# Attention over 4,096 positions: row maxima at two per step, each between larger pieces of TensorE work, and sums taken out in two parts

**Profile.** How to read it: one execution, slowest core, us unless ns; L and a number is a source line. 1 busy time by engine, 2 the same in 40 slices (tenths; PEclk the granted TensorE clock), 3 DMA queues, 4 the chain that set the end, 5 groups by cost and what they waited for, 6 DMA issues and landing times. The chain is left out here.

```text
span 5763.9 us, 142150 instructions
## 1 busy us (share of the span) xinstructions
PE 4820.0 (84%) x59202; PEld 1864.7 (32%) x59202; DVE 4318.3 (75%) x8855; ACT 2423.0 (42%) x2691; POOL 1816.3 (32%) x2236
## 2 busy tenths in 40 slices
PE   0006999999889998888999999899999988998888
PEld 0001333333333333332333333333333335664433
DVE  8997677777678778877777777667777717887898
ACT  0000555555444454444555555455555554552111
POOL 0006666666211111111666666666630000000000
PEclk9996999999999999999999999999999998888999
DMA  9901000000022222222000000000000000000000
GB/s 364 388 8 28 5 5 5 5 8 10 18 58 67 69 68 66 67 72 62 5 5 5 7 6 10 21 5 5 5 8 4 4 14 1 0 0 10 16 16 17
DMA packets 139309, 221.73 MB, mean 38 GB/s; under 512 B 82984, under 2 KB 109360, under 8 KB 130096
## 3 DMA queue, kind: packets, MB, share of 16 engines
q0 software_dynamic: 73872, 68.61, 4.7%
q1 hardware_dynamic: 59024, 78.09, 4.4%
q10 hardware_dynamic: 5904, 67.44, 2.8%
HBM read 111.79 MB, written 76.87 MB: 33 GB/s over the span
## 5 line engine op out<-in xcount | busy, mean ns | idle before, releaser
L363 DVE TENSOR_REDUCE mx<-M 128x1 f32<-128x512 f32 x4096 | 2649.8, 685 | 913.3 <-PE M L86 888.7
L241 ACT ACTIVATE probs<-S 128x1024 f32<-128x1024 f32 x2048 | 2037.9, 1022 | 2031.9 <-PE S L86 2013.0
L86 PE MATMUL M<-k_stack,q_stack 96*32 96x512 f16 x16384 | 1560.8, 389 | 267.5 <-DVE mx L363 123.7
L86 PE MATMUL S<-q_stack,k_stack 97*32 97x512 f16 x16384 | 1250.8, 380 | 13.7 <-PEq L1606 5.7
L298 PE MATMUL O<-probs,v 128*32 128x512 f32 x8192 | 1077.6, 594 | 0.5 <-ACT o_sums L233 0.3
L955 POOL DMA_INDIRECT gval<-in_edge_values,gidx x1024 | 969.4, 947 | 342.9 <-issue 342.9
L306 PE MATMUL O<-probs,ones 128*32 128x512 f32 x8192 | 1075.6, 593 | 0.0
L86 PEld LDWEIGHTS M<-k_stack,q_stack 96*32 96x32 f16 x16384 | 433.8, 94 | 1477.9 <-DVE mx L363 1084.7
L86 PEld LDWEIGHTS S<-q_stack,k_stack 97*32 97x32 f16 x16384 | 463.1, 97 | 763.5 <-issue 515.9
L789 POOL DMA_INDIRECT slot_table<-ev,idx x640 | 622.9, 973 | 239.8 <-issue 239.8
L306 PEld LDWEIGHTS O<-probs,ones 128*32 128x32 f32 x8192 | 264.1, 110 | 437.6 <-issue 327.4
(11 more groups left out here) (180 smaller groups left out, 3225.3 us busy)
## 6 DMA issues: line engine op xcount, KB each, us to landing
slot_table<-edge_zero ACTq DMA_DIRECT2D x32, 2048.0 KB, 15.8
edge_rc<-in_edges SPq DMA_DIRECT2D x32, 1024.0 KB, 11.8
list<-slot_table POOLq DMA_DIRECT2D x128, 256.0 KB, 3.3
slots<-slot_table POOLq DMA_DIRECT2D x128, 256.0 KB, 3.3
gval<-in_edge_values,gidx POOLq DMA_INDIRECT x1024
k_stack<-stage SPq DMA_DIRECT2D x384, 32.0 KB
q_stack<-stage SPq DMA_DIRECT2D x384, 32.0 KB
slot_table<-ev,idx POOLq DMA_INDIRECT x640
```

What stands on the lines that cost most here:

```text
L86: last = pe.matmul(out[r:r + D, :], stationary[:, r:r + D], moving, **flags)
L241: act.activation(t["probs"][:, (g * self.STEPS + s) % PROBS, :], t["S"][:, s % 2, :], ACT.Exp, scale=SCALE) \
L363: dve.reduce_max(t["mx8"][:, row, kc:kc + 1], bank, AX.X).then_inc(self.m_taken, 1)
```

**Timings so far.**

| | before |
|---|---|
| median of 3 runs | 5759.35 us (5758.21 to 5768.15) |
| profiled execution, its own time | 5765.72 us |
| span of its profile | 5763.9 us |
| TensorE matmul (PE) busy | 4820.0 us, 84% |
| VectorE (DVE) busy | 4318.3 us, 75% |
| ScalarE (ACT) busy | 2423.0 us, 42% |
| GpSimd (POOL) busy | 1816.3 us, 32% |
| mean granted TensorE clock | 0.97 |

**Reference program.**

```python
x_norm = _group_norm(x, norm_w, norm_b)                # x: (4, 128, 64, 64)
qkv = jnp.einsum('oc,bchw->bohw', qkv_w, x_norm) + qkv_b[None, :, None, None]
q, k, v = jnp.split(qkv, 3, axis=1)
...
attn = jnp.einsum('bhid,bhjd->bhij', q, k) * scale     # 4 heads of 32, 4096 x 4096 each
attn = jax.nn.softmax(attn, axis=-1)
out = jnp.einsum('bhij,bhjd->bhid', attn, v)
...
out = jnp.einsum('oc,bchw->bohw', proj_w, out) + proj_b[None, :, None, None]
return x + out
```

**Patch.** The plan gives each step of a turn two maxima instead of nine in four steps, and numbers them five steps ahead, so that the first ten of a chunk are made in the last five steps of the turn two before its own (for the first turns, ahead of them); the row item comes directly after the last maximum, in step 58 instead of step 60. In the turns that lead into a new image the same rate holds. The weighted sums move from the odd to the even step, and each step is now scores, maximum, sums of one kind, maximum. The partial maxima `mx8` have two buffers. ScalarE takes the weighted sums and the sums of weights out of O in two halves, each behind its own semaphore, one step apart. The normalised input `xn` has three buffers instead of two and is made three steps ahead instead of five.

```diff
@@ -96,7 +96,8 @@
     STEPS = KT * 2
     BANKS = 2
     TURNS = B * NCH
-    XN, STAGES, QS = 2, 2, 3
+    XN, STAGES, QS = 3, 2, 3
+    AHEAD = 5
     SPREAD = 3 * HEADS * 16
 
     def __init__(self, nc, ctx, t):
@@ -106,7 +107,8 @@
         self.nc, self.t = nc, t
         self.xn_ready = sem("xn_ready")
         self.s_ready, self.p_ready = sem("s_ready"), sem("p_ready")
-        self.o_added, self.o_out, self.o_taken = sem("o_added"), sem("o_out"), sem("o_taken")
+        self.o_summed, self.o_added = sem("o_summed"), sem("o_added")
+        self.o_out, self.o_taken = sem("o_out"), sem("o_taken")
         self.m_ready, self.m_taken = sem("m_ready"), sem("m_taken")
         self.mx_final, self.mrow_out, self.mrow_in = sem("mx_final"), sem("mrow_out"), sem("mrow_in")
         self.recip_own, self.high_own = sem("recip_own"), sem("high_own")
@@ -128,20 +130,19 @@
             if b + 1 < NCH:
                 first.append([("k", b + 1), ("v", b + 1)])
         first.append([("row", 0)])
+        first.append([("max", 1, n) for n in range(2 * self.AHEAD)])
         self.number([sum(first, [])])
         for g in range(self.TURNS):
             steps = [[] for _ in range(self.STEPS)]
             b, c = g // NCH, g % NCH
-            late = c == NCH - 1 and b + 1 < B
-            if g + 1 < self.TURNS:
-                n = 0
-                for s in range(self.STEPS):
-                    upto = 16 * max(0, s - 2) // 7 if late else (s + 1) * 9 // 4
-                    while n < min(upto, 128):
-                        steps[s].append(("max", g + 1, n))
-                        n += 1
-                assert n == 128
-                steps[60].append(("row", g + 1))
+            for s in range(self.STEPS):
+                ahead = s + self.AHEAD
+                chunk = g + 1 + ahead // self.STEPS
+                if chunk < self.TURNS:
+                    n = ahead % self.STEPS * 2
+                    steps[s] += [("max", chunk, n), ("max", chunk, n + 1)]
+                    if n + 2 == 2 * self.STEPS:
+                        steps[s].append(("row", chunk))
             if g > 0:
                 steps[30].append(("proj", g - 1))
             if g + 2 < self.TURNS:
@@ -150,7 +151,7 @@
                 for i in range(2):
                     steps[10 + 8 * i].append(("k", (b + 1) * NCH + i))
                     steps[12 + 8 * i].append(("v", (b + 1) * NCH + i))
-            if late:
+            if c == NCH - 1 and b + 1 < B:
                 for i in range(2, NCH):
                     steps[8 * (i - 1) - 1].append(("k", (b + 1) * NCH + i))
                     steps[8 * (i - 1) + 4].append(("v", (b + 1) * NCH + i))
@@ -227,10 +228,14 @@
                 self.done_xn += 1
 
         def take_sums(g):
-            act.wait_ge(self.o_added, (g + 1) * KT)
+            act.wait_ge(self.o_summed, (g + 1) * KT)
             if g > 0:
                 act.wait_ge(self.o_taken, g)
-            act.activation(t["os"][:, :, :], t["O"][:, :, :], ACT.Identity).then_inc(self.o_out, 1)
+            act.activation(t["os"][:, 0, :], t["O"][:, 0, :], ACT.Identity).then_inc(self.o_out, 1)
+
+        def take_weights(g):
+            act.wait_ge(self.o_added, (g + 1) * KT)
+            act.activation(t["os"][:, 1, :], t["O"][:, 1, :], ACT.Identity).then_inc(self.o_out, 1)
 
         for g in turns:
             for s in range(self.STEPS):
@@ -242,11 +247,14 @@
                    .then_inc(self.p_ready, 1)
                 if s == 1 and g > 0:
                     take_sums(g - 1)
-                while self.done_xn < self.xn_before(g + 1, min(s + 5, self.STEPS - 1)):
+                if s == 2 and g > 0:
+                    take_weights(g - 1)
+                while self.done_xn < self.xn_before(g + 1, min(s + 3, self.STEPS - 1)):
                     self.normalise_xn(act, self.done_xn)
                     self.done_xn += 1
         if end:
             take_sums(self.TURNS - 1)
+            take_weights(self.TURNS - 1)
 
     def tensor(self, pe, turns, start, end):
         t = self.t
@@ -290,18 +298,21 @@
             g, kt = kt_all // KT, kt_all % KT
             block = g // NCH * NCH + kt // QT
             if kt == 0 and g > 0:
-                pe.wait_ge(self.o_out, g)
+                pe.wait_ge(self.o_out, 2 * g - 1)
             if kt % QT == 0 and g % NCH == 0:
                 pe.wait_ge(self.m_taken, self.index["v", block] + 1)
             pe.wait_ge(self.p_ready, kt_all * 2 + 2)
             for h in range(HEADS):
-                pe.matmul(O[h * D:(h + 1) * D, 0, :], v[:, self.key_block(block) * QT + kt % QT, h * D:(h + 1) * D],
+                last = pe.matmul(O[h * D:(h + 1) * D, 0, :], v[:, self.key_block(block) * QT + kt % QT, h * D:(h + 1) * D],
                           probs[:, (kt_all * 2 + h // 2) % PROBS, h % 2 * CH:(h % 2 + 1) * CH],
                           start=(kt == 0), stop=(kt == KT - 1))
+            last.then_inc(self.o_summed, 1)
 
         def weight_sums(kt_all):
 
-            kt = kt_all % KT
+            g, kt = kt_all // KT, kt_all % KT
+            if kt == 0 and g > 0:
+                pe.wait_ge(self.o_out, 2 * g)
             for h in range(HEADS):
                 last = pe.matmul(O[h * D:(h + 1) * D, 1, :], t["ones"][:, :],
                                  probs[:, (kt_all * 2 + h // 2) % PROBS, h % 2 * CH:(h % 2 + 1) * CH],
@@ -327,11 +338,10 @@
                 todo = list(self.plan[g + 1][s])
                 if todo:
                     item(*todo.pop(0))
+                if hp == 0 and step > 0:
+                    weighted_sums(step // 2 - 1)
                 if hp == 1 and step > 1:
-                    weighted_sums((step - 3) // 2)
-                    if todo:
-                        item(*todo.pop(0))
-                    weight_sums((step - 3) // 2)
+                    weight_sums(step // 2 - 1)
                 for n, what in todo:
                     item(n, what)
         if end:
@@ -352,15 +362,15 @@
             if kind == "row":
 
                 dve.wait_ge(self.m_taken, n)
-                dve.reduce_max(t["mx"][:, :], t["mx8"][:, :, :], AX.X).then_inc(self.mx_final, 1)
+                dve.reduce_max(t["mx"][:, :], t["mx8"][:, block % 2, :, :], AX.X).then_inc(self.mx_final, 1)
                 if block > 0:
                     dve.wait_ge(self.mrow_in, block * 16)
             dve.wait_ge(self.m_ready, n + 1)
             if kind == "max":
                 kc, row = what[2] // 16, what[2] % 16
-                if what[2] == 0 and block > 0:
-                    dve.wait_ge(self.mx_final, block)
-                dve.reduce_max(t["mx8"][:, row, kc:kc + 1], bank, AX.X).then_inc(self.m_taken, 1)
+                if what[2] == 0 and block > 1:
+                    dve.wait_ge(self.mx_final, block - 1)
+                dve.reduce_max(t["mx8"][:, block % 2, row, kc:kc + 1], bank, AX.X).then_inc(self.m_taken, 1)
             if kind == "row":
                 dve.tensor_scalar(t["mrow"][:, :], bank[0:HEADS * QT, 0:128], -1.0 / MROW, None, ALU.mult) \
                    .then_inc(self.m_taken, 1)
@@ -387,7 +397,7 @@
 
         def reciprocals(n, g):
             if n == 0:
-                dve.wait_ge(self.o_out, g + 1)
+                dve.wait_ge(self.o_out, 2 * g + 2)
             last = dve.reciprocal(t["os"][:, 1, n * W:(n + 1) * W], t["os"][:, 1, n * W:(n + 1) * W])
             if n == self.RECIPS - 1:
                 last.then_inc(self.recip_own, 1)
@@ -1582,7 +1592,7 @@
                 "xn": sb("x_norm", [128, Attention.XN, CH], F32, l0),
                 "o_t": sb("o_t", [128, CH], F32, l0),
                 "os": sb("o_sums", [128, 2, CH], F32, l0),
-                "mx8": sb("mx8", [128, HEADS * QT, NCH], F32, l0),
+                "mx8": sb("mx8", [128, 2, HEADS * QT, NCH], F32, l0),
                 "mx": sb("mx", [128, HEADS * QT], F32, l0),
                 "mrow": sb("mrow", [HEADS * QT, 128], F16, l0),
                 "wqk": sb("w_qk", [128, 2 * C], F32, l0),
```

**Estimate beforehand.** The prediction took TensorE to bound the attention turns. Savings of 160 us in 23 turns and 80 us in 8, with perhaps 10 more from halved sums, led to 5510 us, range 5425 to 5595 us in 8 of 10 cases.

**Outcome.** The edit saved 4.4% of the run time.

| | before | after |
|---|---|---|
| median | 5760.03 us (5758.21 to 5768.15) | 5498.15 us (5493.83 to 5522.73) |
| ratio to before | | 0.9556, 95% interval 0.953 to 0.9581 |
| profiled execution, its own time | 5765.72 us | 5522.73 us |
| span of its profile | 5763.9 us | 5520.8 us |
| PE busy / DVE busy / ACT busy | 84% / 75% / 42% | 85% / 79% / 45% |

The changed kernel is 262 us faster by the medians, 243 us between the profiled executions. Its six runs spread with the granted clock: 5493.83 to 5501.81 us at 0.962 to 0.964, 5518.99 and 5522.73 us (the profiled one) at 0.958 and 0.959. The timeline of the changed kernel, which answers to the earlier trace rows: two steps in the first image's turns, without the weight loads (start, length, engine, line, tiles, count, [idle before, releaser]).

A forecast was written before the change was run, and what follows sets the result against it.

The forecast's parts named there:

- a wait that each pair of steps had: Attention turns, pair of steps: TensorE idle 0.32 us before a maximum held by VectorE; this wait should go.
- A pair of steps with four maxima: Attention turns: such a pair without the wait takes 3.79 - 0.32 = 3.47 us, a turn of 32 pairs 111 us.
- 118 us for a regular turn: Turns without table maxima beside: 118 us instead of 125, 7 us saved in each.
- the row product: Directly behind a turn's last maximum: adds an estimated 1.3 us, since it waits for VectorE twice.
- the 6 us "which stay": In each turn: queries, projection, reciprocals and keys take some 6 us, unchanged by the edit.
- The turns with table maxima beside: Eight turns, 132.5 us each before: 10 us saved in each, 80 us together.
- 240 had been forecast for all 31: Whole kernel: 160 us saved over 23 turns plus 80 us over 8 turns with table maxima beside.
- The split: Taking the sums out in halves: may save 10 us more over the kernel.
- The slower way: Attention: denser TensorE work lowers the granted clock to 0.90; turn 130 us, kernel about 5900; slower by over 0.2%: chance 0.05.

**Why the prediction was right in total and wrong in several of its terms.**

**The main cause.** The forecast saw TensorE as the engine that is short in the attention turns, and its loss in a wait that each pair of steps had: three maxima without sums between them go through two banks, and the third stands until VectorE has reduced the first. That is what the change removes. A pair of steps with four maxima goes from 3.79 to 3.46 us, 3.47 was forecast. With the old order of the sums put back into the changed kernel the pair took 3.79 us again, a regular turn (one without VectorE's table maxima beside, and not leading into a new image) 125.9 instead of 115.4 us, and the kernel 5816 us, more than the 5760 us of before; with the new order alone in the kernel before (and the buffers of normalised input that it needs) it took 5527 us, 233 of the 262 us. The order of TensorE's work carries the gain. In a regular turn the even rate and the five steps ahead add to it only where the order holds: without it the turn is 125.9 us (125.5 before), with it 119.2 becomes 115.4, of which the split sums are 0.5. In the second image's turns, with table maxima beside, the rest of the change helps without the order too: 133.6 us before, 128.1 with the old order put back, 123.7 with the new order alone, 119.4 with the whole change.

**The turn was sized too long.** The forecast had 118 us for a regular turn: 111 for 32 pairs, about 6 for queries, projection, reciprocals and keys, said to stay as they were, and 1.3 for the row product that now stands behind the last maximum. Measured are 115.4. The pairs are right (32 x 3.46 = 110.7), and so is the row product: it waits 39.1 / 32 = 1.22 us a turn, and its pair takes 4.87 us instead of 3.46. The term that failed is the 6 us "which stay": 115.4 - 110.7 - (4.87 - 3.46) leaves 3.3. Much of those 6 us were also maxima that waited for VectorE. In a stretch of 620 us, five turns, such waits were 15.0 us before, about 9 of them right behind a reciprocal or the product that follows the reciprocals, and in the matching five turns after:

```profile
PE M L279 <- DVE mx L365: 6.0, 5, 1.2
PE M L86 <- DVE mx L373: 1.2, 3, 0.5
```

The second line holds them: from 3.0 us a turn they fell to 0.2. The likely reason is that a third maximum now comes 1.74 us behind the first, where VectorE has freed the bank after 1.19, so that a reduction late by half a microsecond holds up nobody. The turns with table maxima beside, sized at 10 us saved without a sum, saved 14.2. Together the turns that gained gave 213 + 100 = 313 us, where 240 had been forecast for all 31, plus 10 for the split.

**A loss was not foreseen.** The forecast let all 31 turns gain. The three that lead into a new image lost 62 us instead. There the new keys are made in the same turn whose maxima read them, since the ring of keys has to be freed first, and the even rate brings the first maximum of a block of keys four steps behind the keys' own product. Twelve copies of 32 KB must land in between:

```profile
1416.31 8.27 SPq L456 DMA_DIRECT2D k_stack<-stage  x12
```

```profile
1426.00 0.14 PEld L86 LDWEIGHTS M<-k_stack,q_stack 96*32 96x32 f16 x4 [5.11 <-issue]
1426.03 0.62 PE L86 MATMUL M<-k_stack,q_stack 96*32 96x512 f16 x4 [4.64 <-DMA k_stack<-stage]
...
1426.41 1.94 PE L317 MATMUL O<-probs,ones 128*32 128x512 f32 x8
...
1428.12 0.66 PE L86 MATMUL M<-k_stack,q_stack 96*32 96x512 f16 x4
```

Both are timelines of the changed kernel: the copies start at 1416.31, TensorE stands from 1421 on, and the maximum starts at 1426.03, 9.7 us behind the first copy. Eighteen such waits, six in each of the three turns, are 90 us. And each is followed by a piece at half the clock. Here the sums show it: they take 1.71 us to the next start (1426.41 to 1428.12), and 0.86 at the full clock (1003.86 to 1004.72 in a turn of the first image). With the keys two steps earlier and the maxima three steps ahead instead of five, which puts eight steps in between instead of four, the waits were 7 us, the time at the lower clock inside the attention 15 instead of 124 us, and the kernel took 5399 us. So the change as it stands leaves about 100 us where it was put into those three turns, and only part of them was a loss against before: there the maxima of the new image began at step 3, so that a block's first maximum came five to ten steps behind its keys' product, and the waits on key copies in the first of these turns were 0.9 us.

The Trainium skill, "DMA: Bandwidth & Descriptors", section "Bandwidth", says of transfers from HBM that GpSimd issued that those under 64 KB are dominated by their descriptors. Whether that holds for these copies inside SBUF, issued by SyncE, no run here shows: twelve of 32 KB, 384 KB in all, took 9.7 us until their reader started, and none was made larger.

**The split** was given 10 us. With the sums taken out in one piece again a regular turn took 115.9 instead of 115.4 us, and the profiled execution 14 us longer.

**The slower way did not come as told.** It was that denser TensorE work would lower the granted clock to the 0.90 that the kernel before had from 560 to 700 us. That 0.90 was no sign of dense work: the clock was 0.52 from 560 to 588 us, almost all of it ahead of the first turn's first exponential at 584 us, and 1.00 from 588 to 700. In the regular turns of the changed kernel TensorE is busy 256.95 of 260 us and the clock stays at 1.00. It fell behind waits, not behind dense work.

That the total came out so near is luck: the misses cancel, 313 us gained less 62 lost is about the 250 that were forecast for all turns together. The direction and the wait that goes were read rightly.

**What to carry to other kernels.**

Where one engine fills a few banks for another to empty, look at the order in which it fills them before the rate: measure how long after a fill its bank is free again (1.19 us here) and put enough other work between a fill and the next use of its bank (1.74 us here), with some to spare for the times when the emptying engine is late. An even schedule that is made to run earlier must be checked in the turns whose data is made in the same turn: count the time from the last product through all its copies to the first reader. A predicted sum that comes out right should still be taken apart by stage, as two errors may hide in it.

**What the hardware showed that was not expected.**

In the changed kernel each stop of TensorE for 3.9 to 6.9 us inside the attention was followed by a stretch at the lower of its two clock levels, 1.2 instead of 2.4 GHz: 19 stops of over 3 us, 18 of them for keys and one between two parts of the program, and 19 such stretches, each 3.4 to 10.2 us long. With the waits for keys taken away, 109 of the 124 us at the lower clock went with them, in turns that do the same work. A long stop is not the only thing that comes before a fall: in the kernel before, five stretches of 3.4 us at the lower level came in the turns that lead into a new image without any stop of over 3 us, the first behind waits of 0.6, 1.0 and 0.6 us within 8 us, the second behind one of 1.8 us.

The Trainium skill, "TensorE: Matmul & The Clock Gate", section "HAM oscillation — how this bites in real kernels", tells of a matmul loop that waits for a DMA in each tile of K and begins every tile at the lower clock. The trace agrees: all 18 waits for key copies were followed by it.
